# Reciprocal of the first experts' sigmoid as exp(-ln) on ScalarE, in pairs of blocks, in place of VectorE's reciprocal

## The diff under test

ScalarE no longer adds 1 and VectorE no longer takes the reciprocal. VectorE adds 1 to a pair of blocks (the last pair is a single block) and holds the sum below the largest bfloat16; ScalarE then takes `Ln` of the sum, scaled by 2^-64, into float32, and `Exp` of its negative with the scale put back by a bias (`shift_back`, -64 ln 2). Exp of the gate and the multiplication by up now also take a pair in one instruction. ScalarE inverts a pair after it has issued the next pair's Exp; VectorE weighs pair p - 2 after the add of pair p.

```diff
+PAIRS = [(j, min(j + 2, J0)) for j in range(0, J0, 2)]
...
+SHIFT = 64
+BF16_MAX = float(2.0 ** 128 - 2.0 ** 120)
...
+            done(pool.memset(shift_back[:], -SHIFT * float(np.log(2.0))), "neg_half_set")
...
                 if b >= 1:
-                    act.wait_ge(S_["he_ready"], J0 * b)
+                    act.wait_ge(S_["he_ready"], len(PAIRS) * b)
+
+                def inverse(p):
+
+                    lo, hi = PAIRS[p]
+                    act.wait_ge(S_["eg_ready"], len(PAIRS) * b + p + 1)
+                    if "eg_inv" in cnt:
+                        own(act, "eg_inv")
+                    done(act.activation(flat(ex[:, p % 2, 0:hi - lo]), flat(eg[:, lo:hi]), ACT.Ln, scale=2.0 ** -SHIFT), "eg_ln")
+                    own(act, "eg_ln")
+                    done(act.activation(flat(eg[:, lo:hi]), flat(ex[:, p % 2, 0:hi - lo]), ACT.Exp, bias=shift_back[:], scale=-1.0), "eg_inv")
+
                 for j in range(J0):
                     act.wait_ge(S_["gu_ready"], b * J0 + j + 1)
                     done(act.activation(flat(gu[:, j]), bank0(b, j)[:], ACT.Copy), "gu_sb")
-                    own(act, "gu_sb")
-                    done(act.activation(eg[:, j], gu[:, j, 0, :], ACT.Exp, scale=-1.0), "eg_exp")
-                    own(act, "eg_exp")
-                    done(act.activation(eg[:, j], eg[:, j], ACT.Copy, bias=1.0), "eg_ready")
-                    yield
+                    p, (lo, hi) = j // 2, PAIRS[j // 2]
+                    if j == hi - 1:
+                        own(act, "gu_sb")
+                        done(act.activation(eg[:, lo:hi], gu[:, lo:hi, 0, :], ACT.Exp, scale=-1.0), "eg_exp")
+                        if p:
+                            inverse(p - 1)
+                    yield
+                inverse(len(PAIRS) - 1)
...
-                def weigh_up(j):
-                    done(dve.tensor_tensor(he[:, j], eg[:, j], gu[:, j, 1, :], ALU.mult), "he_ready")
+                def weigh_up(p):
+                    lo, hi = PAIRS[p]
+                    dve.wait_ge(S_["eg_inv"], len(PAIRS) * b + p + 1)
+                    if b and p == 0:
+                        dve.wait_ge(S_["d_ready"], NE * b)
+                    done(dve.tensor_tensor(he[:, lo:hi], eg[:, lo:hi], gu[:, lo:hi, 1, :], ALU.mult), "he_ready")
 
                 yield
                 for j in range(J0):
-                    dve.wait_ge(S_["eg_ready"], J0 * b + j + 1)
-                    with nc.allow_low_precision(reason="the reference rounds each step of this sigmoid to bfloat16"):
-                        done(dve.reciprocal(eg[:, j], eg[:, j]), "e1")
-                    if b and j == 0:
-                        dve.wait_ge(S_["d_ready"], NE * b)
-                    if j:
-                        dve.wait_ge(S_["e1"], cnt["e1"] - 1)
-                        weigh_up(j - 1)
+                    p, (lo, hi) = j // 2, PAIRS[j // 2]
+                    if j == hi - 1:
+                        dve.wait_ge(S_["eg_exp"], len(PAIRS) * b + p + 1)
+                        done(dve.tensor_scalar(eg[:, lo:hi], eg[:, lo:hi], 1.0, BF16_MAX, ALU.add, ALU.min), "eg_ready")
+                        if p >= 2:
+                            weigh_up(p - 2)
                     if j < J0 - 1:
                         yield
-                own(dve, "e1")
-                weigh_up(J0 - 1)
+                weigh_up(len(PAIRS) - 2)
+                weigh_up(len(PAIRS) - 1)
```

More of the change, by code:

```diff
@@ L187, in flamingo @@
         neg_half = sb("neg_half", [P, B * T])
+        shift_back = sb("shift_back", [P, 1])
         gates = sb("gates", [P, 4])
@@ L389, in flamingo @@
                   "s0_masked max0 exp0 attn0_step x1_ready x2_ready x3_ready half_set w1_hi w1_lo "
-                  "fT0_ready fT2_ready fT3_ready fT0_sb f2_hi f2_lo q_full cT_full fT3_sb fTb_ready su_ready gu_ready gu_sb eg_exp eg_ready e1 he_ready "
+                  "fT0_ready fT2_ready fT3_ready fT0_sb f2_hi f2_lo q_full cT_full fT3_sb fTb_ready su_ready gu_ready gu_sb eg_exp eg_ready eg_ln eg_inv he_ready "
                   "router_step router_sb router_exp th_ready hs_ready hsT_ready hsT_sb "
@@ L833, in ffn0 @@
                     own(act, "act_const")
+                    act.wait_ge(S_["neg_half_set"], 2)
+                    act.wait_ge(S_["x1_ready"], B)
                 if b >= 1:
-                    act.wait_ge(S_["he_ready"], J0 * b)
+                    act.wait_ge(S_["he_ready"], len(PAIRS) * b)
[7 more added lines that the diff above has]
+                    done(act.activation(flat(eg[:, lo:hi]), flat(ex[:, p % 2, 0:hi - lo]), ACT.Exp, bias=shift_back[:], scale=-1.0), "eg_inv")
                 for j in range(J0):
@@ L1101, in ffn0 @@
                 pe.wait_ge(S_["hsT_sb"], 2 * (b + 1))
-                pe.wait_ge(S_["he_ready"], J0 * (b + 1))
+                pe.wait_ge(S_["he_ready"], len(PAIRS) * (b + 1))
                 for n in range(8):
```

## The program it belongs to

```python
x = x + jnp.tanh(g_xattn[0]) * _L0_xattn_ref(...)
x = x + jnp.tanh(g_ffn[0]) * _L0_ffn_ref(_layernorm(x), ...)     # the experts below
x = x + jnp.tanh(g_xattn[1]) * _L1_xattn_ref(_layernorm(x), ...)
x = x + jnp.tanh(g_ffn[1]) * _L1_ffn_ref(_layernorm(x), ...)

def _L0_ffn_ref(x, ...):                     # E = 8 experts, I = 176
    ...
    ge = jnp.einsum('nh,eih->nei', xb, wg)   # bfloat16
    ue = jnp.einsum('nh,eih->nei', xb, wu)
    he = jax.nn.sigmoid(ge) * ue             # the sigmoid of the change
    de = jnp.einsum('nei,ehi->neh', he, wd)
    routed = (comb.astype(jnp.bfloat16)[:, :, None] * de).astype(jnp.float32).sum(axis=1)
    return x + shared_out + routed
```

## The kernel as it stood

| | |
|---|---|
| time, median of 3 runs | 513.54 us (512.9 to 515.51) |
| profiled execution | 517.67 us, its span 515.9 us |
| TensorE (PE) busy | 437.7 us, 85% |
| VectorE (DVE) busy | 329.4 us, 64% |
| ScalarE (ACT) busy | 248.5 us, 48% |
| GpSimd (POOL) busy | 135.2 us, 26% |

### Profiler output for the unedited kernel

How to read it: one execution, slowest core, us unless ns; L and a number is a source line. 1 busy time by engine, 2 the same in 40 slices (tenths; PEclk the granted TensorE clock), 3 DMA queues, 4 the chain that set the end, 5 groups by cost and what they waited for, 6 DMA issues and landing times. The chain is left out here.

```text
span 515.9 us, 8174 instructions
## 1 busy us (share of the span) xinstructions
PE 437.7 (85%) x2827; PEld 352.8 (68%) x2827; DVE 329.4 (64%) x778; ACT 248.5 (48%) x542; POOL 135.2 (26%) x138
## 2 busy tenths in 40 slices
PE   1677998868689988899988999879797769999996
PEld 0344443537579777798778897778797557778875
DVE  0889277553888557996569984578522146555894
ACT  1124587524458546496472885351452234444322
POOL 5625000003400127001153010523067630000640
PEclk9998899887779999999999999778998869999998
DMA  6994400035000000000000000113032522221230
GB/s 170 307 352 81 63 1 1 0 114 176 0 2 1 2 2 0 1 2 1 1 1 1 1 2 0 46 34 107 1 102 104 170 76 82 83 74 52 81 104 20
DMA packets 27768, 31.19 MB, mean 60 GB/s; under 512 B 5104, under 2 KB 25120, under 8 KB 27472
## 3 DMA queue, kind: packets, MB, share of 16 engines
q1 hardware_dynamic: 23328, 23.92, 14.6%
q0 software_dynamic: 4400, 6.75, 5.8%
HBM read 25.68 MB, written 7.60 MB: 65 GB/s over the span
## 5 line engine op out<-in xcount | busy, mean ns | idle before, releaser
L1647 DVE RECIPROCAL egh<-egh 128x256 bf16<-128x256 bf16 x44 | 76.6, 1742 | 8.2 <-ACT egh L842 8.2
L1285 PE MATMUL bank<-kv,probs 128*128 128x65 f32 x512 | 64.1, 269 | 2.0 <-DVE ctxn L1755 1.9
L1285 PEld LDWEIGHTS bank<-kv,probs 128*128 128x128 f32 x512 | 62.4, 191 | 2.7 <-ACT probs L922 1.7
L922 ACT ACTIVATE probs<-bank 128x512 f32<-128x512 f32 x64 | 37.5, 589 | 26.9 <-PE bank L1268 26.1
L1728 DVE TENSOR_REDUCE negm<-bank 128x2 f32<-128x512 f32 x64 | 41.5, 685 | 4.2 <-PE bank L1242 4.1
L1242 PE MATMUL bank<-Kh,Qs 128*128 128x256 f32 x128 | 32.5, 346 | 12.4 <-DVE negm L1728 5.7
L838 ACT ACTIVATE gu_all<-bank 128x512 bf16<-128x512 f32 x44 | 26.1, 594 | 33.6 <-PE bank L1080 33.5
L1264 PE MATMUL bank<-Qs,Kh 128*128 128x256 f32 x128 | 42.0, 328 | 0.0
L665 POOL TENSOR_SCALAR veps<-mv 128x2 f32<-128x2 f32 x12 | 2.7, 226 | 143.6 <-DVE mv L1479 143.6
L1268 PE MATMUL bank<-negmT,sel 128*128 128x256 f32 x128 | 37.1, 290 | 3.6 <-ACT negmT L912 3.6
L676 POOL TENSOR_TENSOR W<-w_in,W 128x512 fp32r<-128x512 f32 x24 | 30.0, 1280 | 32.1 <-issue 27.8
(11 more groups left out here) (212 smaller groups left out, 967.5 us busy)
## 6 DMA issues: line engine op xcount, KB each, us to landing
xs<-f3A SPq DMA_DIRECT2D x1, 2432.0 KB, 9.7
xin<-xs SPq DMA_DIRECT2D x19, 128.0 KB, 2.0
ys<-y SPq DMA_DIRECT2D x19, 128.0 KB, 1.9
w_q<-in_wq SPq DMA_DIRECT2D x2, 1024.0 KB, 14.0
w_o<-in_woT SPq DMA_DIRECT2D x1, 2048.0 KB, 11.6
w_in<-in_L_ffn_Wg SPq DMA_DIRECT2D x8, 256.0 KB, 3.4
w_in<-in_L_ffn_Wu SPq DMA_DIRECT2D x8, 256.0 KB, 2.8
w_in<-in_L_ffn_Wd SPq DMA_DIRECT2D x8, 256.0 KB, 3.2
```

The costliest lines, as they stand in the source:

```text
L922: done(act.activation(flat(pT[:, n % 3]), bank1(b, FILL_ST + h)[:], ACT.Exp), "p_ready")
L1285: ins = pe.matmul(bank_v(b, h // 2)[:, at:at + DC + 1], pT[:, n % 3, lt, t * P:(t + 1) * P], kv[:, b * T + lt], start=(lt == 0), stop=(lt ...
L1647: done(dve.reciprocal(eg[:, j], eg[:, j]), "e1")
```

## Timing with the edit

The edit cost 15.7% of the run time.

The changed kernel takes 594.26 us (median) against 513.78 us: ratio 1.1567, 95% interval 1.1537 to 1.1598, slower. The time lies above the stated range, which ended at 585 us.

A forecast was written before the change was run, and what follows sets the result against it. It took TensorE to bind batch 0, VectorE the later score maxima, and three engines to be nearly full in the softmax stretch. 513.5 + 8 (batch 0) + 33 (three later batches) gave about 555 us, range 528 to 585.

The forecast's parts named there:

- the assumption that the two functions come from two tables: On ScalarE, every pair changes tables there and back: 48 loads, 61.6 us, 2.67 us more per pair in all.
- about 1.2 us per pair shows: 8 us: Batch 0: of 2.67 us more per pair, ScalarE's idle time takes some 1.5, so 8 us show.
- forecast 15 us longer per batch: Later batches: six inversions behind the maxima, 22.5 us, less some 4 us and 2.7 us of slack, 15 us later.
- 2.7 us of ScalarE's slack: Softmax stretch at 220 to 240 us: ScalarE busy 17.33 of 20 us, the rest free to take inversions.
- the 4 us gained: Score maxima of each later batch: two or three reciprocals leave VectorE's path, about 4 us per batch, 12 us in all.
- 8 + 3 x 11 = 41: Whole kernel: 8 us longer in batch 0, and 11 us in each of three later batches, 33 us.
- The forecast's other side: Whole kernel: one table holds both functions, no reload between them, only VectorE's relief left, about 502 us; chance of faster 0.13.

## Afterwards

### Why the prediction was right about the way and short of the size

**The main cause is the 48 function-table loads, shown.** The changed kernel took 594.26 us instead of 513.78. An inversion is the logarithm and the exponential of one pair of blocks, and ScalarE takes a logarithm from one table and the exponential after it from another, 24 times there and 24 times back, 1283 ns each, 61.6 us of its time. With the logarithm replaced by a copy, and nothing else changed, the kernel took 515.17 us instead of 594.26; with the change whole but one table for both functions (9 loads in all) 524.4 us; with loads in every second pair 559.61 us; and the kernel before, its reciprocals kept and 48 loads added, with 9.7 us of one-column activations to call for them, 591.49 us against 514.67 us beside it.

**Right: the assumption that the two functions come from two tables,** 48 loads of 1283 ns, and that this outweighs what VectorE gains. No row of the kernel before showed it; it was assumed, and the trace has exactly 48 besides the first. The Trainium skill, "ScalarE: Activation LUTs", section "Table sets: the hidden batching unit", says that a table exists which holds both functions, so that a logarithm and then an exponential need one load. The run with the loads placed by hand agrees: 9 loads served all 24 pairs, in 524.4 us. Without those hand-placed loads the changed kernel got 48: the existence of a common table did not mean that it was used.

**Wrong: batch 0, "about 1.2 us per pair shows: 8 us".** It measured 20.2 us (and six pairs at 1.2 us are 7, not 8). The step that failed took 2.67 us more work per pair and subtracted ScalarE's idle time, 1.5 us per pair, as if loads could fill it. ScalarE's busy time in that stage rose by 17.2 us (26.90 to 44.12) and its idle time did not shrink but grew, from 11.15 to 14.15 us (38.05 - 26.90, 58.27 - 44.12). Most of that idle time was a round trip of the weight folding that runs beside the blocks there: ScalarE copies a product, VectorE subtracts, TensorE makes the next, ScalarE copies that. ScalarE's waits for such products came to 8.9 us of the idle time before and 10.5 us after. With inversions of 3.9 us standing ahead of the copies, TensorE waited (18.1 us for VectorE's result of the copy, once 8.1 us behind two inversions in a row), and ScalarE afterwards waited for TensorE as before. TensorE, which had bound the stage, was busy for 35.10 of 38.05 us before and for 39.24 of 58.27 us after: 16.1 of the 20.2 us are its waiting, 4.1 its matmuls, longer at a mean clock of 0.80 instead of 0.96.

**Near: the softmax stretch, forecast 15 us longer per batch.** In batches 1 to 3 the inversions run among the second attention's softmax, and the forecast took their time less 2.7 us of ScalarE's slack. Taken between the same instructions it grew by 17.0, 17.1 and 20.1 us in batches 1, 2 and 3. In batch 2 ScalarE got 18.3 us more work (19.27 to 37.60), and the idle time fell only from 3.34 to 2.13 us, so here too the slack was filled only in part. In batch 3 ScalarE was idle for 4.96 of 42.67 us. That stretch is 2.94 us longer than batch 2's, and all of it is TensorE's busy time, 29.44 against 26.49 us for 191 and 192 matmuls, at a granted clock of 0.74 against 0.81; TensorE's waiting is the same, 13.2 us. Why the clock was lower there stays open. The reading that ScalarE, nearly full there, would become the bound was right; logarithm and exponential of the inversion took 0.63 and 0.72 us instead of the assumed 0.589 each.

**Wrong: "the 4 us gained" among the maxima.** In the stage where VectorE reduces the scores to their maxima, the forecast took two or three reciprocals per batch off the path. The gain was 2.1 to 2.3 us per batch. Two reciprocals of 1742 ns did leave that stage (VectorE's busy time fell from 20.37 to 17.73 us), but only one of them stood ahead of the last reduction: in batch 2 the second began at 214.86 us, as that reduction ended. The last reduction ended 1.15 us earlier in the stage. The other 0.9 us came from ScalarE, which before took an exponential and an add of 0.42 us each between its copy of gate and up and its copy of the maxima.

**Left out: TensorE's clock behind the softmax stretch.** In the stretch after batch 2's softmax the same 167 matmuls took 24.48 us of TensorE time instead of 22.07, the granted clock being 0.90, a mean of its two levels, 2.4 and 1.2 GHz, instead of 1.00, the upper one throughout. TensorE had waited 6.11 us for VectorE's last multiplication by up just ahead; the same matmul showed 0.28 us before that wait and 0.41 after it. The stretch is 2.41 us longer, as much as TensorE's busy time. From 291.93 to 295.00 us the granted clock was 0.50, the lower level, and from 300 us on 1.00. The like stretch of batch 1 grew by 2.8 us, and what follows batch 3's softmax, to the end, by 1.9 us. The length of the wait does not decide this by itself: with a copy for the logarithm TensorE waited 1.59 us there and the clock behind it was 0.53 for 2.9 us, while with the hand-placed loads it waited 1.62 us and the clock stayed at 1.00. What does, and what the clock alone is worth in the other stages, stays open.

The sum by stage of the span: 20.2 in batch 0, then per batch 1 to 3 the maxima -2.3, -2.1, -2.1, the softmax 17.0, 17.1, 20.1, what follows 2.8, 2.4, 1.9; together 75.0 of the measured 75.2 us. The forecast had 8 + 3 x 11 = 41. Of the 34 us that it lacked, 12.2 lie in batch 0, 9.2 in the softmax stretches, 7.1 in the stretches left out, and 5.5 in the gain put too high.

**Without the loads the move gains nothing.** The forecast's other side was one table for both functions and VectorE's relief alone, about 502 us. With one table and 9 loads the kernel took 524.4 us; with a copy for the logarithm, so with one load and no reciprocals, VectorE was busy for 263.8 us instead of 329.4 and the time was the same (515.17 against 514.67 us, ratio 1.0016, 0.9978 to 1.0055). In that run the 2.1 us won among the maxima were lost again: batch 0 was 1.9 us longer, and in batch 2 the softmax stretch, where ScalarE's busy time rose from 19.27 to 21.65 us, was 1.4 us longer and the one behind it, at the lower clock, 1.6. ScalarE kept the two activations of an inversion per pair there; a run that only takes the reciprocals away was not made, so what VectorE's relief alone is worth is not shown.

### What to carry to other kernels

Before a function is moved to ScalarE, ask which table it comes from and count the changes of table in program order, not the functions; then look in the built program's trace for the loads, since a table that holds both functions may exist and not be chosen. Idle time of an in-order engine may be the answer time of another engine, and then it is no room for new work: here a stage with 29% of ScalarE idle took none of 17 us. And busy time taken off one engine need not show in the time: 66 us less of VectorE's, for 4 us more of ScalarE's (248.5 to 252.5), gained nothing here, with a copy in place of the logarithm.

### What was not expected of the hardware

A load cost more than itself: 79.1 us (594.26 with the logarithm, 515.17 with a copy in its place) for 48 loads is 1.65 us each, against 1.283 us of duration. Between the two profiled spans, 76.8 us apart, TensorE's waiting grew by 46.9 us and its busy time, for the same 2827 matmuls, by 29.9 us (433.5 to 463.4), at a mean granted clock of 0.873 against 0.936. Where only 8 loads were added, at a batch's first and last inversion, they cost 524.4 - 515.17 = 9.2 us, 1.15 us each, with an uncertainty of some 4 us on the sum.

No pause shows around a load. The load at 261.73 begins 0.02 us after the activation ahead of it has ended (261.08 + 0.63), and the activation behind it begins 0.01 us after its end (261.73 + 1.28, 263.02). The Trainium skill, "ScalarE: Activation LUTs", section "What ACT_TABLE_LOAD costs", gives about 1283 ns for the load, which every row here agrees with, and about 1380 ns of draining beside it, about 2.66 us for a switch. In this trace that draining isn't there, and two loads with the two activations between and behind them fit in 3.9 us.

The inversion's exponential, which reads 512 float32 columns and a bias from SBUF, takes 0.72 us, where the logarithm, which reads as many bfloat16 columns and no such bias, takes 0.63. Which of the two differences makes it was not tried.
